# State-space scan: products with C two steps at a time, rings of six, du transposes and one norm transpose moved

### What is the reference?

```python
xs, res = jnp.split(x @ W_in, 2, axis=-1)            # 256 inner channels each
u = _silu(conv4(xs) + conv_b)                        # causal, depthwise
dt, Bm, Cm = jnp.split(u @ W_x, [64, 80], axis=-1)   # 16 states
delta = softplus(dt @ W_dt + b_dt)
A = -jnp.exp(A_log)
def step(h, inp):
    d_t, B_t, C_t, u_t = inp
    h = jnp.exp(d_t[:, :, None] * A) * h + d_t[:, :, None] * B_t[:, None, :] * u_t[:, :, None]
    return (h, jnp.einsum('bdn,bn->bd', h, C_t))
y = (ys + u * D) * _silu(res)
x = x + y @ W_out
x = x + tanh(_layernorm(x) @ weight @ aux_weight1 @ aux_weight2 + bias)
```

### Which lines change?

The rings `h` and `hC` get six slots, numbered through all turns. POOL multiplies two steps by C in one operation. `duT` is kept once instead of twice; `duT2` and `duT3` go from steps 21 and 22 to 13 and 14, ahead of `xs2` and `xs3`, which go two steps later. `hT0` goes from step 59 to step 5 of the next turn, and after the last turn for the last sequence. On ACT the copies follow the same order. Waits that follow from it (`ln2_norm`, `do_ffn`, the addresses of `duT`, the list of jobs for the last sequence) change with it.

```diff
-        duT = sb("duT", [P, 2 * TT * DI], mamba)
+        duT = sb("duT", [P, TT * DI], mamba)
-        NQ, NC, NBR = 4, 8, 3
+        NQ, NC, NBR, NR = 4, 8, 3, 6
-        h = sb("h", [P, 4, HALF], mamba)
+        h = sb("h", [P, NR, HALF], mamba)
-        hC = sb("hC", [P, 4, HALF], mamba)
+        hC = sb("hC", [P, NR, HALF], mamba)
...
             return ((["xnT0", "xnT1"] if prep else []) + (["yt2", "yt3"] if carry else [])
-                    + (["xs0", "xs1", "xs2", "xs3"] if prep else []) + ["duT2", "duT3"] + (["out1", "ffn0"] if carry else [])
+                    + (["hT0"] if carry else []) + (["xs0", "xs1"] if prep else []) + ["duT2", "duT3"] + (["xs2", "xs3"] if prep else [])
+                    + (["out1", "ffn0"] if carry else [])
...
-                    + (["gate0", "gate1", "gate2", "gate3", "duT0", "duT1"] if prep else []) + ["hT0"])
+                    + (["gate0", "gate1", "gate2", "gate3", "duT0", "duT1"] if prep else []))
...
-              "xs0": (5, 6, 7, 8), "xs1": (9, 10, 11, 12), "xs2": (13, 14, 15, 16),
-              "xs3": (17, 18, 19, 20), "duT2": 21, "duT3": 22, "out1": (23, 24, 25, 26), ..., "hT0": 59,
+              "xs0": (5, 6, 7, 8), "xs1": (9, 10, 11, 12), "duT2": 13, "duT3": 14,
+              "xs2": (15, 16, 17, 18), "xs3": (19, 20, 21, 22), "hT0": 5, "out1": (23, 24, 25, 26), ...
...
             def pool_turn(b):
-                    q, k = v // 2, v % 4
-                    if v % 2 == 0:
+                    q, k = v // 2, (b * NU + v) % NR
+                    if v % 2 == 1:
                         pool.wait_ge(s_cld[q % NC], 16 * (b * (NSH // NC) + q // NC) + 16)
-                    pool.wait_ge(s_scan, b * NU + v + 1 + SCAN0)
-                    pool.wait_ge(s_sum, b * NU + v - 3 + SUM0)
-                    pool.tensor_tensor(hC[:, k, :], h[:, k, :], c_all[:, q % NC, :], ALU.mult).then_inc(s_hC, 1)
-                    if v % 2 == 1 and v < HU:
-                        pool.tensor_copy(h_last[:, v - 1:v + 1], h[:, k - 1:k + 1, HALF - 1]).then_inc(s_last, 1)
+                        pool.wait_ge(s_scan, b * NU + v + 1 + SCAN0)
+                        pool.wait_ge(s_sum, b * NU + v - NR + 1 + SUM0)
+                        pool.tensor_tensor(hC[:, k - 1:k + 1, :], h[:, k - 1:k + 1, :],
+                                           c_all[:, q % NC, :].unsqueeze(1).to_broadcast([P, 2, HALF]), ALU.mult).then_inc(s_hC, 2)
+                        if v < HU:
+                            pool.tensor_copy(h_last[:, v - 1:v + 1], h[:, k - 1:k + 1, HALF - 1]).then_inc(s_last, 1)
...
             def scan(b, v):
-                dve.wait_ge(s_hC, b * NU + v - 3 + HC0)
-                if v >= HU + 4:
+                dve.wait_ge(s_hC, b * NU + v - NR + 1 + HC0)
+                if v >= HU + NR:
                     dve.wait_ge(s_last, b * NS + NS)
-                elif v >= 4:
-                    dve.wait_ge(s_last, b * NS + (v - 4) // 2 + 1)
-                nc.vector.tensor_tensor_scan(h[:, k, :], dA[:, q % NQ, dt, :], p_tr[:, k, :],
+                elif v >= NR:
+                    dve.wait_ge(s_last, b * NS + (v - NR) // 2 + 1)
+                elif b:
+                    dve.wait_ge(s_last, b * NS)
+                nc.vector.tensor_tensor_scan(h[:, (b * NU + v) % NR, :], dA[:, q % NQ, dt, :], p_tr[:, k, :],
```

More of the change, by code:

```diff
@@ L213, in build_hybrid_block @@
         c_pvd, c_pread, c_base, c_wo, c_x3, c_ffn, c_tanh, c_out = sem("pv_products"), sem("p_read"), sem("p_base_ready"), sem("wo_ready"), sem("x3_ready"), sem("ffn_ready"), sem("ffn_tanh"), sem("out_tile")
-        SCAN0, TR0, HC0, SUM0 = 8, 8, 16, 4
+        SCAN0, TR0, HC0, SUM0 = 8, 8, 16, 8
         block = ctx.enter_context(nc.Block())
@@ L227, in jobs_of @@
             if b == NB:
-                return ["ffn0", "yt2", "yt3", "out1", "hT1", "ffn1"]
+                return ["hT0", "ffn0", "yt2", "yt3", "out1", "hT1", "ffn1"]
             return ((["xnT0", "xnT1"] if prep else []) + (["yt2", "yt3"] if carry else [])
-                    + (["xs0", "xs1", "xs2", "xs3"] if prep else []) + ["duT2", "duT3"] + (["out1", "ffn0"] if carry else [])
+                    + (["hT0"] if carry else []) + (["xs0", "xs1"] if prep else []) + ["duT2", "duT3"] + (["xs2", "xs3"] if prep else [])
+                    + (["out1", "ffn0"] if carry else [])
                     + (["xdbl0", "xdbl1", "bt0", "bt1", "z0", "z1", "z2", "z3"] if prep else [])
                     + ["yt0", "yt1"] + (["hT1"] if carry else []) + ["out0"] + (["ffn1"] if carry else [])
-                    + (["gate0", "gate1", "gate2", "gate3", "duT0", "duT1"] if prep else []) + ["hT0"])
+                    + (["gate0", "gate1", "gate2", "gate3", "duT0", "duT1"] if prep else []))
         ORDER = [(b, job) for b in range(-1, NB + 1) for job in jobs_of(b)]
@@ L282, in gate_at @@
             return gate[:, (2 * b + half) % 3, piece * HALF:(piece + 1) * HALF]
-        AT = {"xnT0": 1, "xnT1": 2, "yt2": 3, "yt3": 4, "xs0": (5, 6, 7, 8), "xs1": (9, 10, 11, 12), "xs2": (13, 14, 15, 16),
[1 row of a table removed]
+        AT = {"xnT0": 1, "xnT1": 2, "yt2": 3, "yt3": 4, "xs0": (5, 6, 7, 8), "xs1": (9, 10, 11, 12), "duT2": 13, "duT3": 14,
[1 row of a table added]
               "bt0": 32, "bt1": 34, "z0": 35, "z1": 36, "z2": 38, "z3": 39, "yt0": 41, "yt1": 42, "hT1": 43, "out0": (44, 45, 46, 47),
[1 row of a table removed]
[1 row of a table added]
               "skip0": (24, 26), "skip1": (40, 48),
@@ L558, in duT_out @@
             def duT_out(turn, k):
-                first = side(turn if k >= 2 else turn + 1, TT * DI) + 2 * k * DI
+                first = 2 * k * DI
                 take_out(turn, f"duT{k}", duT[:, first:first + 2 * DI], ACT.Copy)
@@ L605, in spread @@
                         col = side(b, TT * NS) + (half * TPH + t) * NS + i
-                        first = side(b, TT * DI) + (half * TPH + t) * DI
+                        first = (half * TPH + t) * DI
                         last = nc.scalar.activation(duB[:, q % NQ, t, :], duT[:, first:first + DI], ACT.Copy, scale=b_tok[:, col:col + 1])
@@ L632, in copies @@
                                 yt_out(b, k)
+                        if due("hT0"):
+                            hT_out(b, 0)
                     if prep:
@@ L636, in copies @@
                                 xs_out(b, k)
+                    for k in range(2, 4):
+                        if due(f"duT{k}"):
+                            duT_out(b, k)
                     if due("xs3"):
@@ L640, in copies @@
                         silu_gate(b)
-                    for k in range(2, 4):
-                        if due(f"duT{k}"):
-                            duT_out(b, k)
                     if carry and due("ffn0"):
@@ L665, in copies @@
                                 duT_out(b, k)
-                    if due("hT0"):
-                        hT_out(b, 0)
                 for q in range(NSH):
@@ L699, in _ @@
                 act_turn(b)
+            hT_out(NB, 0)
             ffn_out_half(NB, 0)
@@ L832, in ln2_norm @@
                 if b > 0:
-                    wait_full(dve, b - 1 + c, f"hT{c}")
+                    wait_full(dve, b, f"hT{c}")
                 rstd_diagonal(1, c).then_inc(s_xn[1], 1)
@@ L1219, in do_hT @@
             def do_hT(turn, c):
-                pe.wait_ge(s_xn[1], half_of(turn - c, c))
+                pe.wait_ge(s_xn[1], half_of(turn - 1, c))
                 turn_scaled(turn, f"hT{c}", x_res, 1, c)
@@ L1224, in do_ffn @@
                 if part == 0:
-                    wait_emptied(pe, turn - 1 + c, f"hT{c}")
+                    wait_emptied(pe, turn, f"hT{c}")
                     nc.tensor.matmul(start_job(turn, f"ffn{c}"), ones_row[:, :], f_brow[:, :].unsqueeze(1).to_broadcast([1, TPH, DM]),
@@ L1246, in add_state @@
             def add_state(b, v):
-                half, k, dt = v // HU, v % 4, v % 2
+                half, k, dt = v // HU, (b * NU + v) % NR, v % 2
                 pe.wait_ge(s_hC, b * NU + v + 1 + HC0)
@@ L1281, in pe_turn @@
                                 do_yt(b, k)
+                        if v == AT["hT0"]:
+                            do_hT(b, 0)
+                    for k in range(2, 4):
+                        if v == AT[f"duT{k}"]:
+                            do_duT(b, k)
                     if prep:
@@ L1285, in pe_turn @@
                                 do_xs(b, k, AT[f"xs{k}"].index(v))
-                    for k in range(2, 4):
-                        if v == AT[f"duT{k}"]:
-                            do_duT(b, k)
                     if carry and v in AT["out1"]:
@@ L1318, in pe_turn @@
                                 do_duT(b, k)
-                    if v == AT["hT0"]:
-                        do_hT(b, 0)
             pe.wait_ge(s_cen, 1)
@@ L1353, in _ @@
                 pe_turn(b)
+            do_hT(NB, 0)
             for part in range(2):
```

### Where does the old version spend its time?

One profiled execution on the slowest core, in us unless ns is written; L12 is line 12 of the kernel. 1 busy time (PEld: TensorE's weight loads), 2 busy tenths in 40 slices (PEclk: granted clock), 3 DMA queues, 4 the chain that ended last, 5 costly groups with the idle time before them and its releaser, 6 DMA issues. The chain is left out here.

```text
span 710.2 us, 10738 instructions
## 1 busy us (share of the span) xinstructions
PE 552.3 (78%) x3436; PEld 434.6 (61%) x3436; DVE 562.9 (79%) x840; ACT 482.0 (68%) x925; POOL 495.1 (70%) x483
## 2 busy tenths in 40 slices
PE   5866988977796898789689876578866777988953
PEld 3335656766665777776567665467743566777842
DVE  3066999996998898799499879989932498999950
ACT  2349879997979699797879979879812324543321
POOL 1013898798998779889487989969942746777212
PEclk9877999999999998999899999999985999999875
DMA  5041423213432131344212143424110100100000
GB/s 166 10 142 41 149 93 104 83 60 105 136 108 98 52 100 65 105 129 129 66 63 87 60 130 116 128 69 115 35 31 15 30 15 16 31 16 16 30 16 30
DMA packets 43867, 53.11 MB, mean 75 GB/s; under 512 B 5346, under 2 KB 22948, under 8 KB 43812
## 3 DMA queue, kind: packets, MB, share of 16 engines
q1 hardware_dynamic: 42676, 52.41, 24.2%
q10 hardware_dynamic: 1136, 0.02, 0.1%
HBM read 47.70 MB, written 2.62 MB: 71 GB/s over the span
## 5 line engine op out<-in xcount | busy, mean ns | idle before, releaser
L441 POOL TENSOR_TENSOR hC<-h,c_all 128x512 f32<-128x512 f32 x256 | 340.7, 1351 | 73.2 <-DVE h L901 27.6
L1254 PE MATMUL p_y<-ident,hC 128*128 128x128 f32 x1024 | 162.5, 286 | 22.9 <-POOL hC L441 18.0
L616 ACT ACTIVATE dA<-delta,a_neg 128x512 f32<-128x512 f32 x256 | 168.4, 712 | 9.0 <-DVE h L901 8.8
L901 DVE TENSOR_TENSOR_SCAN h<-dA,p_tr 128x512 f32<-128x512 f32 x128 | 149.5, 1200 | 24.9 <-ACT dA L616 11.7
L607 ACT ACTIVATE duB<-duT,b_tok 128x256 f32<-128x256 f32 x384 | 162.8, 497 | 0.7 <-issue 0.4
L901 DVE TENSOR_TENSOR_SCAN h<-dA,h_last,p_tr 128x512 f32<-128x512 f32 x128 | 156.0, 1258 | 7.2 <-POOL hC L441 3.9
L1254 PEld LDWEIGHTS p_y<-ident,hC 128*128 128x128 f32 x1024 | 125.6, 147 | 50.7 <-POOL hC L441 35.8
L1243 PE MATMUL p_tr<-ident,duB 128*128 128x128 f32 x768 | 124.5, 290 | 37.8 <-ACT duB L607 27.9
L1243 PEld LDWEIGHTS p_tr<-ident,duB 128*128 128x128 f32 x768 | 94.7, 149 | 75.8 <-ACT duB L607 41.2
L1160 PE MATMUL p_a<-xnT,w_conv 128*128 128x512 f32 x128 | 63.5, 596 | 1.4 <-ACT yg L565 1.4
L844 DVE TENSOR_TENSOR p_tr<-z_exp,b_all 128x512 f32<-128x512 f32 x64 | 59.2, 926 | 0.0
(11 more groups left out here) (152 smaller groups left out, 857.7 us busy)
## 6 DMA issues: line engine op xcount, KB each, us to landing
c_all<-bc_scratch SPq DMA_DIRECT2D x128, 256.0 KB, 3.2
b_all<-bc_scratch SPq DMA_DIRECT2D x32, 256.0 KB, 3.6
x_in<-in_L_attn_a_x_dram SPq DMA_DIRECT2D x4, 512.0 KB, 5.0
x_res<-in_L_attn_a_x_dram SPq DMA_DIRECT2D x8, 256.0 KB, 4.2
xa<-xs SPq DMA_DIRECT2D x8, 256.0 KB, 2.7
out_dram<-ob SPq DMA_DIRECT2D x8, 256.0 KB, 2.3
h<-in_L_attn_a_conv_w_dram SPq DMA_DIRECT2D x1, 512.0 KB, 6.8
bc_scratch<-xdbl SPq DMA_DIRECT2D x4, 128.0 KB, 3.0
```

Of the source, the lines that this page charges most:

```text
L441: pool.tensor_tensor(hC[:, k, :], h[:, k, :], c_all[:, q % NC, :], ALU.mult).then_inc(s_hC, 1)
L616: nc.scalar.activation(dA[:, q % NQ, dt, :], delta[:, first:first + HALF], ACT.Exp, scale=a_neg[:, dt * NS + i:dt * NS + i + 1]).then_inc( ...
L901: nc.vector.tensor_tensor_scan(h[:, k, :], dA[:, q % NQ, dt, :], p_tr[:, k, :], h_last[:, v - HU:v - HU + 1] if half else 0.0, ALU.mult, A ...
L1254: last = nc.tensor.matmul(p_yT[:, at:at + P], hC[:, k, t * P:(t + 1) * P], ident[:, :], is_transpose=True, start=(v % HU == 0 and t % 2 == ...
```

### How fast was the old version?

| | |
|---|---|
| median of 3 runs | 711.91 us (708.93 to 712.52) |
| the profiled execution's own time | 712.14 us |
| its span | 710.2 us |
| DVE busy | 562.9 us (79%) |
| PE busy | 552.3 us (78%) |
| POOL busy | 495.1 us (70%) |
| ACT busy | 482.0 us (68%) |
| DVE busy from 45 to 165, 165 to 285, 285 to 405, 405 to 520 us | 109.42, 107.80, 103.99, 103.58 us |
| POOL busy in the same stretches | 92.82, 100.90, 98.97, 106.36 us |
| ACT busy in the same stretches | 107.39, 100.96, 102.82, 94.83 us |
| granted TensorE clock in the same stretches | 0.90, 0.92, 0.96, 0.96 |

### What did the forecast say?

The prediction took DVE's scans, and the waits in front of them, to bound the kernel. It summed 9 + 8 + 2 - 4 - 1 = 14 us gained, from 711.9 to 698 us, range 685 to 711.

### Faster or slower?

Change in run time: +4.9%.

| | before | after |
|---|---|---|
| median | 710.85 us (4 runs) | 746.1 us (744.34 to 747.15, 4 runs) |
| ratio to before, 95% interval | | 1.0494 (1.0458 to 1.0531) |
| span of the profiled execution | 710.2 us | 742.6 us |
| granted TensorE clock, mean | 0.908 | 0.905 |

The account below looks back on a forecast made before the run.

Parts of the forecast that it names:

- That VectorE sets the time: In the four state-space turns: DVE works 104 to 109 of each 115 to 120 us, so its scans set the time.
- That only the waits in front of its scans count: In the four state-space turns: what counts is the waits in front of DVE's scans; no separate size given.
- The turn boundary: Between turns: moving hT0 to step 5 of the next turn removes DVE's 3.12 us wait at three boundaries, 9 us gained.
- The bank ring: At step 23: with duT before xs2 and xs3, TensorE's wait and DVE's wait for out1 go, 8 us gained.
- The tail: At the kernel's end: the last hT0 now stands behind the last sum, 1 us lost.
- The moves together: The turn boundary's 9 us and the bank ring's 8 us, less 1 us at the tail.
- The pairs: POOL's products by C: joining two saves 0.14 us a pair, 18 us of POOL's time; with rings of six, 2 us gained.
- The lateness of the even product: At the end of each half: even products wait for the odd scan, up to 1 us on eight occasions, perhaps 4 us lost.
- The way to the slower side: Sums and back transposes reach TensorE in bursts, each of 128 pairs delaying a scan 0.2 us: 720 us; chance slower 0.08.

### Why was the prediction wrong?

The forecast was 698 us; the kernel took 746.1. **The main cause is contention between VectorE (DVE in the profile) and GpSimd (POOL): the product with C of two steps in one operation is a GpSimd instruction of 2.4 us instead of 1.3, and a VectorE instruction that reads two tensors of SBUF and starts while it runs waits until it ends.** With the same two products, started at the same moment but written as two instructions, the kernel took 708.5 us: 37.6 us of the loss hang on the length of the one instruction. VectorE's multiply of du and B went from 926 to 1372 ns and was 28.6 us busier in all. With the changed kernel's multiply replaced by a minimum that leaves out B and has one input in PSUM, it took 672 ns beside the same products, and the kernel took 716.6 us.

The Trainium skill, SBUF — State Buffer, section "Who interferes with whom", says that a DVE instruction with two SBUF inputs contends with a GpSimd instruction that reads SBUF, that one with a single SBUF input outside the two-port modes does not, and that whoever comes first holds the shared port for its whole instruction. The trace agrees for the products: the 32 multiplies that start inside a pair take up to 2136 ns and end 0.55 to 0.56 us after it, the scans with one large input in SBUF are unchanged at 1200 ns, and the wait is shorter, a multiply of 1.14 us instead of 2.12, when GpSimd's instruction is half as long. It doesn't agree for every GpSimd instruction: five multiplies start 0.7 to 0.8 us into GpSimd's power of 128x4 elements (`rstd`, 1.04 to 1.67 us) and still take 666 to 669 ns. The same section says that `tensor_scalar` can run in a two-port mode and contend; here the capping of delta, one SBUF input, rose from 869 to 1257 ns, and the three of its eight that start inside a pair take 2.17 to 2.23 us, which agrees.

Point by point:

- **That VectorE sets the time** was right, and is the reason why its longer instructions showed: it was 41.3 us busier after the change, its idle time fell by 8.9 us, and the span grew by 32.4 us. That only the waits in front of its scans count was wrong: this wait lies inside its busy time.
- **The turn boundary, 9 us** (ScalarE no longer waits for the second norm's transpose before the next turn's du times B): right in kind, half in size. With the moves alone (single products, rings of four; 697.9 us) the longest idle there, summed over three boundaries, fell by 4.0 us, from 9.4 to 5.4; other waits came up behind it.
- **The bank ring, 8 us** (du transposed ahead of the convolution, so that the output projection isn't held): right; with the moves alone the wait for the projection fell by 9.2 us.
- **The tail, 1 us** (the last sequence's transpose of the second norm now stands behind the last sum): right; the wait for the last projection grew by 1.7 us.
- **The moves together**: 17 us forecast less 1 at the tail, 13.9 measured with the moves alone and 17.5 with the rings of six as well. Whether the rings of six help isn't settled.
- **The pairs, "128 x 0.14 = 18 us of POOL's time", of which 2 us were counted as gain**: this is the step that failed. GpSimd did become 26.5 us less busy, but it wasn't the bound, and the step took an instruction's length as of no account to the other engines. The pairs cost 52.9 us: with single products and all else of the change the kernel took 693.2 us.
- **The lateness of the even product, 4 us**: right in kind, too small. Two separate products that both wait for the odd scan cost 15.3 us against products that start as soon as they can. VectorE's idle and busy times of these two kernels show where: 3.4 us more at turn boundaries, 4.9 us more before the last output projection's sum, 5.7 us more busy. The last is contention again.
- **The way to the slower side**, a forecast of 720 us, named 26 us of delay through TensorE's queue. The direction came true, the mechanism did not: VectorE's idle in front of the scans fell, from 32.1 to 19.2 us.

The sign could have been doubted from the profile before. There the multiply already ranged from 668 to 1752 ns with an average of 926, while the scan stayed within 1185 to 1221 ns. An instruction of fixed size whose time ranges by 1.1 us, and which ends 0.55 to 0.56 us after GpSimd's product each time that it starts inside one, is waiting inside its busy time.

### What carries over to other kernels?

When instructions of two engines wait for each other, joining two operations of one engine saves little (here 0.13 us a pair) and lengthens the waits of the other (here a multiply of 1.05 us became one of 2.12, every second time). Before joining, look at the spread of the other engine's instructions, minimum against maximum of one shape, and count a busy time far above the minimum as waiting. If operations on GpSimd are joined or moved, give VectorE's instructions beside them one input in PSUM, or keep GpSimd's instructions short.

### What was not expected of the hardware?

Between two GpSimd instructions that stand back to back a waiting VectorE instruction gets in: the multiply took 1.14 us and the two products 2.95 us instead of 2.50. The wait also goes the other way: a pair that starts while a multiply runs takes 2.55 us instead of 2.36. GpSimd's small copies of the last state show it too: in the changed kernel they took 446 ns on average beside the multiply with two inputs in SBUF, and 216 ns beside the minimum with one in PSUM. And in the kernel before, 16.2 us less in the multiply gave only 4.3 us of the kernel's time, while in the changed kernel 44.8 us less in the multiply gave 29.5 us.
